# The bias product of a gated graph network with 128 rows in place of 6

## The chip, the cores and the metric

The kernel runs on one core of a Trainium2 chip. The metric is device time in microseconds of one execution, and its median over the runs shown. Engines are named as in the profile: PE is TensorE's matmul, PEld its weight load, DVE is VectorE, ACT is ScalarE, POOL is GpSimd, SP is SyncE.

## The reference

Four graph layers run one after another on 1354 nodes with 256 features, each on relu(layernorm(x)) and each added to x. The third is the one that the change touches, a gated graph network of five steps:

```python
for _ in range(N_STEPS):
    s_in = state @ in_W.T + in_b
    s_out = state @ out_W.T + out_b
    a_in = Af @ s_in
    a_out = AfT @ s_out
    a = jnp.concatenate([a_in, a_out, state], axis=-1)
    r = jax.nn.sigmoid(a @ r_W.T + r_b)
    z = jax.nn.sigmoid(a @ z_W.T + z_b)
    joined = jnp.concatenate([a_in, a_out, r * state], axis=-1)
    h_hat = jnp.tanh(joined @ h_W.T + h_b)
    state = (1.0 - z) * state + z * h_hat
```

The biases in_b and out_b pass through the adjacency, so each node gets them times its number of neighbours. All bias terms of a gate are therefore one small product: coefficients of six rows (three terms, each in a high and a low part) times six rows that hold node degrees and ones.

## The kernel before

The layers are stages of one program, each with its own scope of tiles and semaphores and a barrier behind it. The adjacency is held on chip as 11 row tiles of fp16 (`g.A` and its transpose `g.AT`); here it is symmetric, and the network runs in the variant with one side (`sides` is 1, `M` is 2).

`gate_weights` is the head of the gated network. SP loads the weights. POOL fills small selector tiles (`blhs`, `elhs`, `dlhs`, `dl1`, `one16`), each step counted in `lhs_ok`; PE waits for 13 of these (L1467) before its first product. PE then makes the degree rows in three column chunks (L1472, with one product of a single row at L1475 behind each), which DVE copies into `deg` (L1523); transposes the state into `nm`; makes the bias rows (L1489 with 128 rows, L1491 with one), which DVE splits into high and low parts and writes into `bw` (L1539); and multiplies the input weights into the gate weights `gw` (L1498).

`gated_steps` then runs five steps, four in a loop and the last one written out. The 1354 nodes are columns in three chunks of 512, 512 and 330. In a step PE first sums states over neighbours (`add_up`, L1604, fp16), ACT and DVE bring the sums to fp32r in a high and a low part (`uv`), and `gates` makes six tiles of 128 features per chunk: two for r, two for z, two for h. Each tile is one accumulation in a PSUM bank: first the bias product (L1646), then 6 products on the sums and 6 on the state (L1631); tiles 4 and 5 take the reset state r x state instead, at the end of the chunk (L1655), after a wait for its low part (L1653). In this part the order of PE is

```python
pe.matmul(gate[m][:, 0:w], bw[:, m * 128:(m + 1) * 128], deg[:, a:a + w], start=True, stop=False)
mm = products(gate[m], m, range(M), pair, w, False, False)
if m < 4:
    mm = products(gate[m], m, (M, M + 1), spair, w, False, True)
```

so there are 6 x 3 x 5 = 90 bias products, 60 with 512 columns and 30 with 330. Between chunks PE also transposes the new state back (`turn`, L1668, after a wait for the new state at L1660), and it begins the next step's sums early (`begin`, L1611). ACT makes the sigmoid and tanh from the gate banks (L1719, L1729), DVE the reset state (L1784, L1786), the new state (L1795 to L1799) and the low parts (L1769, L1776, L1812). The order is the one written out for each engine; semaphores hold it together.

Of the kernel before, what the change touches and what calls it, by code (L numbers as in the profile page):

```python
# [4 lines left out]
F32 = mybir.dt.float32  # L5
F32R = mybir.dt.float32r
# [7 lines left out]
N, D = 1354, 256  # L14
# [1361 lines left out]
def gated_graph(nc, g, d):  # L1376

    symmetric = nc.values_load(g.symmetric[0:1, 0:1], min_val=0, max_val=1)
    with nc.If(symmetric == 1):
        gated_network(nc, g, d, "s", 1)  # L1380
    with nc.Else():
        gated_network(nc, g, d, "a", 2)


def gated_network(nc, g, d, tag, sides):

    with ExitStack() as ctx:
        s = Scope(nc, ctx, "ggnn" + tag)
        gw = [s.sb(f"gw{i}", [128, 2 * sides + 2, 3 * D], F32R) for i in range(2)]
        bw = s.sb("bw", [6, 3 * D], F32R)
        deg = s.sb("deg", [6, N], F32R)
        nm = [s.sb(f"nm{i}", [128, NT, D], F16) for i in range(2)]
        gate_weights(nc, g, d, tag, sides, gw, bw, deg, nm)
        gated_steps(nc, g, tag, sides, gw, bw, deg, nm)


def gate_weights(nc, g, d, tag, sides, gw, bw, deg, nm):
# [4 lines left out]
    with ExitStack() as ctx:  # L1407
        s = Scope(nc, ctx, "gate" + tag)
# [9 lines left out]
        first3 = s.sb("first3", [6, 1], F32)  # L1418
        last3 = s.sb("last3", [6, 1], F32)
        bhi = s.sb("bhi", [6, 3 * D], F32R)  # L1420
        blo = s.sb("blo", [6, 3 * D], F32)
        bank = [s.ps(f"bank{i}", [128, 512], F32) for i in range(8)]
        w_in, v, lhs_ok, g_mm, hi_ok, lo_ok, own_ok, b_mm, d_mm, d_ok, turned, nhi, nlo = (
            s.sem(k) for k in ("w_in", "v", "lhs_ok", "g_mm", "hi_ok", "lo_ok", "own_ok", "b_mm", "d_mm", "d_ok",
                               "turned", "nhi", "nlo"))
        block = s.block()
        HALF = 3 * D // 2
        prods = [(side, k, n) for side in range(sides) for k in range(2) for n in range(2)]
# [3 lines left out]
        @block.sync  # L1432
        def _(sp):
            for i, name in enumerate(("in_W", "out_W")):
                sp.dma_start(win[:, i, :, :], d[name].rearrange("(k p) o -> p k o", p=128)).then_inc(w_in, 16)
            for i, name in enumerate(("r_WT", "z_WT", "h_WT")):
                sp.dma_start(wst[:, :, i * D:(i + 1) * D],
                             d[name].rearrange("(k p) o -> p k o", p=128)).then_inc(w_in, 16)
            for i, name in enumerate(("in_b", "out_b")):
                sp.dma_start(bcol[:, i, :], d[name]).then_inc(w_in, 16)  # L1440
            for i, name in enumerate(("r_b", "z_b", "h_b")):
                sp.dma_start(brow[:, i * D:(i + 1) * D], d[name].unsqueeze(0)).then_inc(w_in, 16)

        @block.gpsimd
        def _(pool):
            n = 0
            for m in (blhs, elhs, dlhs, dl1):
                ap = m[:, :, :, :] if m is blhs else m[:, :, :] if m is dlhs else m[:, :]
                n += 1
                pool.memset(ap, 0.0).then_inc(lhs_ok, 1)  # L1450
                pool.wait_ge(lhs_ok, n)
            pool.memset(one16[:, :], 1.0).then_inc(lhs_ok, 1)
            pool.wait_ge(lhs_ok, 5)
            for q in range(2):
                for side in range(2):
                    pool.memset(dlhs[:, side if sides == 2 else 0, side + 3 * q:side + 3 * q + 1], 1.0).then_inc(lhs_ok, 1)
                pool.memset(elhs[:, 2 + 3 * q:3 + 3 * q], 1.0).then_inc(lhs_ok, 1)
                pool.memset(dl1[:, 2 + 3 * q:3 + 3 * q], 1.0).then_inc(lhs_ok, 1)
            pool.wait_ge(w_in, n_in)
            for q in range(2):  # L1460
                for side in range(2):
                    pool.tensor_copy(blhs[:, side, :, side + 3 * q], bcol[:, side, :]).then_inc(lhs_ok, 1)
# [53 lines left out]
        @block.vector  # L1516
        def _(dve):
            c = Chain(dve, v)
            c.done(dve.reduce_sum(first3[:, :], g.ident[0:6, 0:3], AX.X))
            c.step(dve.reduce_sum(last3[:, :], g.ident[0:6, 3:6], AX.X))  # L1520
            for q, (a, w) in enumerate(CHV):
                dve.wait_ge(d_mm, q + 1)
                dve.tensor_copy(deg[:, a:a + w], bank[6 + q % 2][0:6, 0:w]).then_inc(d_ok, 1)  # L1523
            for t in range(NT):
                dve.wait_ge(nhi, t + 1)
                dve.scalar_tensor_tensor(out=nm[1][:, t, :], in0=bank[t % 4][:, 0:D], scalar=STATE_SCALE,
                                         in1=nm[0][:, t, :], op0=ALU.mult, op1=ALU.subtract).then_inc(nlo, 1)
            for k in range(2):
                dve.wait_ge(hi_ok, k + 1)
                dve.tensor_tensor(gw[1][:, own + k, :], wst[:, 4 + k, :], gw[0][:, own + k, :].bitcast(F32),  # L1530
                                  ALU.subtract).then_inc(own_ok, 1)
            for half in range(2):
                cols = slice(half * HALF, (half + 1) * HALF)
                ps = bank[4 + half][0:6, 0:HALF]
                dve.wait_ge(b_mm, half + 1)
                c.step(dve.tensor_copy(bhi[:, cols], ps))
                c.step(dve.tensor_tensor(blo[:, cols], ps, bhi[:, cols].bitcast(F32), ALU.subtract))
                c.step(dve.tensor_scalar(blo[:, cols], blo[:, cols], last3[:, 0:1], None, ALU.mult))
                c.done(dve.scalar_tensor_tensor(out=bw[:, cols], in0=bhi[:, cols].bitcast(F32), scalar=first3[:, 0:1],  # L1539
                                                in1=blo[:, cols], op0=ALU.mult, op1=ALU.add))  # L1540
            for n, (side, k, half) in enumerate(prods):
                dve.wait_ge(hi_ok, n + 3)
                cols = slice(half * HALF, (half + 1) * HALF)
                dve.tensor_tensor(gw[1][:, 2 * side + k, cols], bank[n % 4][:, 0:HALF],
                                  gw[0][:, 2 * side + k, cols].bitcast(F32), ALU.subtract).then_inc(lo_ok, 1)
# [483 lines left out]
```

## Time and profile before

| | |
|---|---|
| median of 3 runs | 1347.38 us (1346.39 to 1347.45) |
| span of the profiled execution | 1341.9 us |
| PE busy | 1121.5 us (84%) |
| DVE busy | 727.4 us (54%) |
| ACT busy | 357.0 us (27%) |
| POOL busy | 177.5 us (13%) |
| granted clock of PE, mean | 0.910 |

The span runs from the first to the last instruction of one execution. For that execution no time is listed but its span; the median of the runs lies 5.5 us above it. Times inside the trace are microseconds from the start of the span. A row of the timeline merges like instructions that follow one another: its first number is the start of the first, its second the time from there to the end of the last.

### The profile page before, as it was taken

How to read it: one execution, taken by the hardware profiler on the slowest of the kernel's cores; microseconds unless marked ns; L12 is line 12 of the kernel's file. 1: busy time of each engine (PE TensorE's matmuls, PEld its weight loads, DVE VectorE, ACT ScalarE, POOL GpSimd, SP SyncE). 2: the span in 40 equal slices, each digit the busy share in tenths (PEclk: the TensorE clock that was granted, in tenths of full speed). 3: DMA queues.
4: the chain of work that ended last, by engine and by line, in shares of the span. 5: the costliest groups of instructions: out<-in, count | busy, mean ns of one | idle time of the engine just before them, and what ended most of it. 6: DMA issues, size and time to landing. Idle time of an engine off the chain costs nothing. (4 is left out here: it accounts for less than half of the span.)

```text
span 1341.9 us, 19594 instructions
## 1 busy us (share of the span) xinstructions
PE 1121.5 (84%) x7618; PEld 835.7 (62%) x7618; DVE 727.4 (54%) x1226; ACT 357.0 (27%) x674; POOL 177.5 (13%) x160
## 2 busy tenths in 40 slices
PE   3699975999995889688999999999999765587763
PEld 3578842888883468363467675666756543486662
DVE  4452357999975460664134232342323245999976
ACT  4242033333325200413222222232222133121111
POOL 1000002346440000310000000000000010323312
PEclk9889987999996789797999999999999888688887
DMA  7000000000000000103000000000000000000001
GB/s 255 15 1 0 1 33 1 1 0 0 0 1 25 1 1 0 37 4 103 0 1 1 0 0 0 0 0 0 0 0 0 2 15 2 1 1 0 0 11 42
DMA packets 14103, 18.72 MB, mean 14 GB/s; under 512 B 3561, under 2 KB 11904, under 8 KB 14026
## 3 DMA queue, kind: packets, MB, share of 16 engines
q1 hardware_dynamic: 13754, 17.46, 3.9%
q8 instruction: 45, 0.74, 0.2%
q14 instruction: 32, 0.26, 0.1%
q10 hardware_dynamic: 272, 0.26, 0.1%
HBM read 16.33 MB, written 1.39 MB: 13 GB/s over the span
## 5 line engine op out<-in xcount | busy, mean ns | idle before, releaser
L1044 DVE SCALAR_TENSOR_TENSOR gat8h_neg<-gat8h_row,gat_hj,g_AT 128x512 f16<-128x512 f32 (+1 forms) x264 | 163.2, 697 | 12.6 <-ACT gat8h_parts L1024 6.8
L945 PE MATMUL gat8h_ag<-gat8h_vv,gat8h_neg 128*128 128x260 f16 x968 | 169.5, 276 | 0.0
L947 PE MATMUL gat8h_ag<-gat8h_vv,g_AT 128*128 128x130 f16 x968 | 168.0, 221 | 0.0
L1044 DVE SCALAR_TENSOR_TENSOR gat3h_neg<-gat3h_row,gat_hj,g_AT 128x640 f16<-128x640 f32 (+1 forms) x176 | 151.2, 942 | 3.3 <-PE gat3h_row L922 3.3
L1631 PE MATMUL steps_gate<-steps_uv,ggnns_gw 128*128 128x512 f32 (+1 forms) x540 | 135.4, 386 | 0.0
L1604 PE MATMUL steps_sums<-g_AT,ggnns_nm 128*128 128x512 f16 (+1 forms) x660 | 129.0, 354 | 2.9 <-PEq L46 1.9
L1631 PEld LDWEIGHTS steps_gate<-steps_uv,ggnns_gw 128*128 128x128 f32 x540 | 90.1, 188 | 30.7 <-issue 19.5
L945 PE MATMUL gat3h_ag<-gat3h_vv,gat3h_neg 128*128 128x132 f16 x968 | 105.7, 237 | 3.4 <-DVE gat3h_neg L1044 3.2
L945 PEld LDWEIGHTS gat8h_ag<-gat8h_vv,gat8h_neg 128*128 128x128 f16 x968 | 94.8, 98 | 19.7 <-issue 2.7
L945 PEld LDWEIGHTS gat3h_ag<-gat3h_vv,gat3h_neg 128*128 128x128 f16 x968 | 99.8, 108 | 8.2 <-DVE gat3h_neg L1044 6.0
L947 PE MATMUL gat3h_ag<-gat3h_vv,g_AT 128*128 128x66 f16 x968 | 104.8, 207 | 0.0
L1604 PEld LDWEIGHTS steps_sums<-g_AT,ggnns_nm 128*128 128x128 f16 x660 | 63.4, 98 | 65.2 <-DVE steps_uv L1769 3.4
L947 PEld LDWEIGHTS gat3h_ag<-gat3h_vv,g_AT 128*128 128x128 f16 x968 | 96.6, 105 | 0.0
L947 PEld LDWEIGHTS gat8h_ag<-gat8h_vv,g_AT 128*128 128x128 f16 x968 | 94.8, 98 | 0.0
L1321 POOL TENSOR_TENSOR g_x<-g_x,l_mb 128x256 f32<-128x256 f32 x22 | 22.8, 1069 | 520.4 <-issue 445.2
L1631 PE MATMUL steps_gate<-steps_st,ggnns_gw 128*128 128x512 f32 (+1 forms) x360 | 83.1, 366 | 0.0
L1631 PEld LDWEIGHTS steps_gate<-steps_st,ggnns_gw 128*128 128x128 f32 x360 | 64.2, 188 | 9.9
L1024 ACT ACTIVATE gat8h_parts<-gat8h_ag 128x260 f32<-128x260 f32 x88 | 33.8, 384 | 112.1 <-PE gat8h_ag L947 112.1
L1769 DVE SCALAR_TENSOR_TENSOR steps_uv<-steps_sums,steps_uv 128x512 fp32r<-128x512 f32 (+1 forms) x30 | 18.9, 629 | 70.9 <-ACT steps_uv L1703 69.9
L1089 PE MATMUL gat1h_ag<-l_val,gat1h_pt 128*128 128x257 f32 x242 | 55.6, 395 | 0.7 <-DVE gat1h_pt L1107 0.7
L1795 DVE TENSOR_TENSOR steps_rsf<-steps_rsf,g_hT 128x1024 f32<-128x1024 f32 (+1 forms) x15 | 16.5, 1100 | 70.3 <-ACT steps_rsf L1729 70.3
L412 PE MATMUL cosl_ag<-cos_wh,cosl_pt 128*128 128x257 f32 x242 | 53.0, 380 | 1.8 <-DVE g_x L470 1.8
(332 smaller groups left out, 1673.4 us busy)
## 6 DMA issues: line engine op xcount, KB each, us to landing
load_stage<-in_adj_dram SPq DMA_DIRECT2D x10, 677.0 KB, 10.7
g_x<-in_x_dram SPq DMA_DIRECT2D x1, 1280.0 KB
out_dram<-g_x SPq DMA_DIRECT2D x10, 128.0 KB
l_mw<-in_L_lin_dram SPq DMA_DIRECT2D x2, 512.0 KB, 3.9
gates_wst<-in_r_WT_dram SPq DMA_DIRECT2D x1, 768.0 KB
gates_wst<-in_z_WT_dram SPq DMA_DIRECT2D x1, 768.0 KB
gates_wst<-in_h_WT_dram SPq DMA_DIRECT2D x1, 768.0 KB
l_aw<-in_L_W_dram SPq DMA_DIRECT2D x1, 512.0 KB, 3.7
```

The costliest lines, as they stand in the source:

```text
L412: mm = pe.matmul(ag[r % 4][:, 0:D + 1], pt[c][:, t, off:off + 128], wh[:, t, :], start=t == 0, stop=t == NT - 1)
L945: pe.matmul(out, neg[e % MB][c][:, t, off:off + 128], vv[e][:, t, 0:4, :], start=t == 0, stop=False)
L947: mm = pe.matmul(out[:, 2 * V1:4 * V1], g.AT[:, t, (a + i) * 128:(a + i + 1) * 128], vv[e][:, t, 4:6, :], start=False, stop=t == NT - 1)
L1024: act.activation(parts[e][:, a:a + k, :, :], ag[n % NB][:, 0:k * 4 * V1].rearrange("p (i q o) -> p i q o", q=4, o=V1), ACT.Copy).then_inc( ...
L1044: dve.scalar_tensor_tensor(out=neg[e % MB][c][:, t, :], in0=row[c][:, :, :].rearrange("p q i -> p (q i)")[:, 0:wd], scalar=hj[:, t, bass.d ...
L1089: mm = pe.matmul(ag[r % NB][:, 0:V1], pt[c][:, t, (r % 4) * 128:(r % 4 + 1) * 128], b.val[:, t, :], start=t == 0, stop=t == NT - 1)
L1321: pool.tensor_tensor(g.x[:, t, :], g.x[:, t, :], b2[:, :], ALU.add).then_inc(xb_ok, 1)
L1604: mm = pe.matmul(sums[number[("sum", c, m)] % 2][:, 0:w], nm[p][:, t, f * 128:(f + 1) * 128], adj[:, t, a:a + w], start=t + p == 0, stop=t ...
L1631: mm = pe.matmul(out[:, 0:w], wp[:, k, col], x, start=start and n == 1, stop=stop and n == 3 * len(ks))
L1769: dve.scalar_tensor_tensor(out=uv[c % 2][1][:, m, 0:w], in0=sums[n % 2][:, 0:w], scalar=1.0 / STATE_SCALE, in1=uv[c % 2][0][:, m, 0:w].bit ...
L1795: dve.tensor_tensor(ht[:, :, 0:w], ht[:, :, 0:w], old, ALU.subtract).then_inc(upd, 1)
```

## The change

The tiles `bw` and `deg` get 128 partitions in place of 6. GpSimd fills both with zero at the start of the head of the stage, before its other fills. VectorE writes the six rows in use as before, after a wait for the fills. The bias product at L1646 is not edited; as its operands have grown, it now contracts over 128 rows, of which 122 are zero.

```diff
-        bw = s.sb("bw", [6, 3 * D], F32R)
-        deg = s.sb("deg", [6, N], F32R)
+        bw = s.sb("bw", [128, 3 * D], F32R)
+        deg = s.sb("deg", [128, N], F32R)
...
-        w_in, v, lhs_ok, g_mm, hi_ok, lo_ok, own_ok, b_mm, d_mm, d_ok, turned, nhi, nlo = (
+        w_in, v, lhs_ok, g_mm, hi_ok, lo_ok, own_ok, b_mm, d_mm, d_ok, turned, nhi, nlo, rest_zero = (
...
         def _(pool):
+            pool.memset(deg[:, :].bitcast(F32), 0.0).then_inc(rest_zero, 1)
+            pool.memset(bw[:, :].bitcast(F32), 0.0).then_inc(rest_zero, 1)
             n = 0
...
+            dve.wait_ge(rest_zero, 2)
             for q, (a, w) in enumerate(CHV):
                 dve.wait_ge(d_mm, q + 1)
-                dve.tensor_copy(deg[:, a:a + w], bank[6 + q % 2][0:6, 0:w]).then_inc(d_ok, 1)
+                dve.tensor_copy(deg[0:6, a:a + w], bank[6 + q % 2][0:6, 0:w]).then_inc(d_ok, 1)
...
-                c.done(dve.scalar_tensor_tensor(out=bw[:, cols], in0=bhi[:, cols].bitcast(F32), scalar=first3[:, 0:1],
+                c.done(dve.scalar_tensor_tensor(out=bw[0:6, cols], in0=bhi[:, cols].bitcast(F32), scalar=first3[:, 0:1],
```

## Rows read from the trace of the kernel before

**Rows 1.** The head of the profile's page.

```profile
span 1341.9 us, 19594 instructions
```

**Rows 2.** Busy time by stretch: engines, granted clock, share of DMA, GB/s.

```profile
core 0: us, PE busy (x) PEld busy (x) DVE busy (x) ACT busy (x) POOL busy (x), PEclk, DMA share, GB/s
...
614.30:619.00 4.70, 4.70 (x12) 1.28 (x12) 0.00 (x0) 0.00 (x0) 0.00 (x0) 0.58 0.82 251
619.00:627.40 8.40, 8.12 (x47) 4.14 (x46) 4.72 (x12) 3.13 (x10) 0.55 (x4) 1.00 0.61 197
...
666.00:1059.00 393.00, 392.19 (x1831) 266.56 (x1830) 126.04 (x137) 106.35 (x173) 0.00 (x0) 1.00 0.00 0
```

**Rows 3.** Timeline of PE in a chunk of 512: start, time, instruction.

```profile
782.39 0.49 PE L1646 MATMUL steps_gate<-ggnns_deg,ggnns_bw 6*128 6x512 f32 x1
...
785.79 0.49 PE L1646 MATMUL steps_gate<-ggnns_deg,ggnns_bw 6*128 6x512 f32 x1
...
794.02 2.91 PE L1631 MATMUL steps_gate<-steps_rs,ggnns_gw 128*128 128x512 f32 x12
```

**Rows 4.** Groups by line and shape, PE: count, busy us, mean ns, idle.

```profile
L1631 PE MATMUL steps_gate<-steps_rs,ggnns_gw 128*128 128x512 f32 x120 | 29.1, 392 | 0.0
...
L1631 PE MATMUL steps_gate<-steps_rs,ggnns_gw 128*128 128x330 f32 x60 | 10.0, 315 | 0.0
```

**Rows 5.** Timeline of the weight loads in that chunk; idle time before in brackets.

```profile
782.39 0.18 PEld L1646 LDWEIGHTS steps_gate<-ggnns_deg,ggnns_bw 6*128 6x128 f32 x1 [0.36 <-issue]
782.81 1.24 PEld L1631 LDWEIGHTS steps_gate<-steps_uv,ggnns_gw 128*128 128x128 f32 x6 [0.24 <-issue]
...
793.79 2.70 PEld L1631 LDWEIGHTS steps_gate<-steps_rs,ggnns_gw 128*128 128x128 f32 x12
```

**Rows 6.** Waits of the weight loads, 646 to 1059 us: total, times, longest.

```profile
PEld steps_gate L1646 <- issue: 26.9, 86, 0.4
PEld steps_gate L1631 <- issue: 19.5, 90, 0.2
```

**Rows 7.** Timeline of the weight loads in the head, at the one-row products.

```profile
629.35 0.09 PEld L1489 LDWEIGHTS gates_bank<-gates_wst,gates_blhs 128*6 128x6 f32 x1 [0.23 <-issue]
630.08 0.09 PEld L1491 LDWEIGHTS gates_bank<-gates_brow,gates_elhs 1*6 1x6 f32 x2 [0.65 <-issue]
630.82 0.09 PEld L1489 LDWEIGHTS gates_bank<-gates_wst,gates_blhs 128*6 128x6 f32 x2 [0.65 <-issue]
```

**Rows 8.** Timeline of PE in a chunk of 330.

```profile
799.23 0.41 PE L1646 MATMUL steps_gate<-ggnns_deg,ggnns_bw 6*128 6x330 f32 x1
...
801.60 0.41 PE L1646 MATMUL steps_gate<-ggnns_deg,ggnns_bw 6*128 6x330 f32 x1
...
810.02 2.00 PE L1631 MATMUL steps_gate<-steps_rs,ggnns_gw 128*128 128x330 f32 x12
```

**Rows 9.** Groups by line and shape, POOL: two fills of fp32.

```profile
L711 POOL MEMSET gat_row<- 40x1408 f32 x2 | 2.5, 1264 | 170.8 <-POOLq L46 170.8
...
L112 POOL MEMSET g_ident<- 128x128 f32 x1 | 0.2, 204 | 0.1
```

**Rows 10.** Timeline of the head, POOL and PE.

```profile
612.67 0.12 POOL L1450 MEMSET gates_blhs<- 128x24 f32 x1 [29.59 <-POOLq L46]
...
614.27 4.50 PE L1472 MATMUL gates_bank<-g_AT,gates_dlhs 128*6 128x512 f16 x11 [3.33 <-POOL gates_dl L1458]
...
625.24 0.55 POOL L1462 COPY gates_blhs<-gates_bcol 128x2 f32<-128x2 f32 x4 [11.03 <-DMA gates_brow<-in_h_b_dram]
...
627.41 2.75 PE L1489 MATMUL gates_bank<-gates_wst,gates_blhs 128*6 128x384 f32 x8
```

**Rows 11.** Timeline of DVE and PE at the end of a step.

```profile
803.86 0.85 DVE L1786 TENSOR_TENSOR steps_rs<-steps_rsf,steps_rs 128x660 fp32r<-128x660 f32 x1 [0.82 <-ACT steps_rs L1722]
...
807.51 1.29 DVE L1812 SCALAR_TENSOR_TENSOR ggnns_nm<-steps_sums,ggnns_nm 128x512 f16<-128x512 f32 x2 [2.81 <-ACT ggnns_nm L1740]
...
811.86 0.39 PE L1604 MATMUL steps_sums<-g_AT,ggnns_nm 128*128 128x512 f16 x1
```

More of the change, by code:

```diff
@@ L1422, in gate_weights @@
         bank = [s.ps(f"bank{i}", [128, 512], F32) for i in range(8)]
-        w_in, v, lhs_ok, g_mm, hi_ok, lo_ok, own_ok, b_mm, d_mm, d_ok, turned, nhi, nlo = (
+        w_in, v, lhs_ok, g_mm, hi_ok, lo_ok, own_ok, b_mm, d_mm, d_ok, turned, nhi, nlo, rest_zero = (
             s.sem(k) for k in ("w_in", "v", "lhs_ok", "g_mm", "hi_ok", "lo_ok", "own_ok", "b_mm", "d_mm", "d_ok",
-                               "turned", "nhi", "nlo"))
+                               "turned", "nhi", "nlo", "rest_zero"))
         block = s.block()
```

## The prediction

> **What bounds the kernel now.** The page gives a span of 1341.9 us [rows 1] and shares of busy time; these are averages over many stages with different limits, so I went on to single stretches. From 666 to 1059 us the kernel runs the gated steps, and TensorE is busy for 392.2 of 393.0 us at a granted clock of 1.00, with VectorE at a third and ScalarE at a quarter [rows 2]. In this stage TensorE sets the end, and every microsecond taken from its stream comes off the kernel as long as no wait takes its place. Being busy is not being at its best, though, so I looked at the stream itself, product by product.
>
> The products of one gate tile come in a group of 13: one bias product (`L1646`, 6 rows), then 12 with 128 rows (`L1631`). On the timeline of TensorE one bias product starts at 782.39 and the next at 785.79 [rows 3], so a 512-column group takes 3.40 us. The twelve reset products at 794.02 run as one unbroken train of 2.91 us, across a change of gate tile and of accumulator [rows 3]; less the last one's own 0.39 us [rows 4] that is 2.52 us for 11 steps, 0.23 us a product. Thirteen at that pitch would take 2.99 us. So each group loses 0.41 us somewhere.
>
> The weight loads show where. Inside the train the loads follow one another with almost no pause: 12 in 2.70 us, each under the product ahead of it [rows 5]. Around the bias product they stop: its load starts only after 0.36 us of idle time, together with its own product (782.39 in both views), and the next 128-row load idles another 0.24 us and starts when the bias product has nearly gone through [rows 3, 5]. Neither pause has a releaser; both are put down to issue, 26.9 us in 86 cases before `L1646` and 19.5 us in 90 cases before `L1631` [rows 6]. No other engine is waited for.
>
> Why there? The second pause precedes an ordinary gate product with no semaphore wait in front of it, so a wait is not the cause. A new accumulator is not: the reset train passes from gate tile 4 to 5 without a break. What changes at exactly these two places is the number of rows, 128 to 6 and back. The same happens elsewhere: in the head of the stage the one-row products of `L1491`, among 128-row products of `L1489`, have 0.65 us of load idle time on either side, where 128-row loads have 0.23 between themselves [rows 7].
>
> **The change part by part.** *90 bias products with 128 rows (60 of 512 columns, 30 of 330).* If the row count is what stops the loads, the bias load can go under the product ahead and the next load under the bias product, and a group takes 13 pitches. For 512 columns that saves 3.40 - 2.99 = 0.41 us. For 330 columns a group takes 801.60 - 799.23 = 2.37 us; the reset train is 12 in 2.00 us, less the last one's 0.315, over 11 steps: 0.153 us a product, 1.99 for 13, and 0.38 us saved [rows 4, 8]. Groups that begin after sums or transposes lose about as much: they have the same two row changes. Sum: 60 x 0.41 + 30 x 0.38 = 24.6 + 11.4 = 36.0 us. The bias product with 128 rows has no row of its own; its price is bounded below by the pitch of the 128-row products (saving 36.0) and above by what it costs now (saving 0). I take the first, since in type, columns and row count it is then the same as the products beside it. Its load is then one like those of the train, 12 of which fit into 2.70 us under their products [rows 5].
>
> *The page that speaks against it.* The loads of the reset train [rows 5] start under products that use all 128 rows, as they do themselves. The Trainium skill, page "TensorE: Matmul & The Clock Gate", section "The mechanism" (of Part 3), says that loads overlap with products in flight "only when row_grp differs", that is when the two use other row groups of the array. By that rule a 128-row bias load would still wait, and the sum would be a saving of nothing; the trace does not agree with it, since 12 loads of one row count go through in 2.70 us without a pause.
>
> *Two zero fills on GpSimd, ahead of everything it does in the head of the stage.* They are 1354 and 768 elements a partition. The nearest fills are 1408 elements in 1.264 us and 128 in 0.204 us [rows 9]: 0.83 ns an element, so 1.22 + 0.73 = 1.95 us. The small fills queued behind them release TensorE: GpSimd starts at 612.67 and TensorE at 614.27, having waited 3.33 us for the last of them [rows 10]. So TensorE's whole head moves by 1.95 us. Nothing further on hides this: the next thing from outside, the loaded biases, is ready at 625.24 plus 0.55 us of copies, but TensorE only comes to its product at 627.41 [rows 10]; it is later than its data already. The clock decides how much of it counts: TensorE runs its first products at the low level (0.58 on average to 619.00, 1.00 after that [rows 2]). If the clock rises at the same moment as now, 1.95 us of half speed is spared and the fills cost about 1.0; if it stays low for another stretch as long as the first train (4.50 us [rows 10]), half of that is added and they cost 4.2. I take 1.95, the plain shift.
>
> *VectorE's wait for the two fills* stands before its copy of the first degree chunk. The fills end at 612.67 + 1.95 = 614.6, and the chunk cannot come before TensorE's first train of 4.50 us is through: nothing. VectorE's copies write 6 rows as before. The wider tiles cost no time. One more semaphore to clear: nothing that I can see in a row.
>
> *What a faster TensorE could run into.* At most four bias products lie between a producer's last input and its use, so a cover shrinks by at most 1.6 us. In the last chunk of a step, where products are shortest, the low half of the reset state is ready at 803.86 + 0.85 = 804.71 and its products start at 810.02 [rows 8, 11]: 5.3 us. The turned tiles are ready at 807.51 + 1.29 = 808.80, and the next step's sums start at 811.86: 3.1 us, with two bias products between [rows 11]. Both stay covered by more than 2 us.
>
> *Sum.* The profiled execution spans 1341.9 us [rows 1], and the median of the runs, 1347.4, is 5.5 above it, which I leave as it is. Span: 1341.9 - 36.0 + 1.95 = 1307.9. Time: 1347.4 - 36.0 + 1.95 = 1313.4.
>
> **The rivals.** *(a) Half of it.* Only one of the two pauses goes, for example because the first product of a new accumulator with this operand still waits for the stream ahead, or a wait behind the 2 to 5 us covers takes some back. The two pauses are of like size, so about 18 us are left: 1347.4 - 18 + 1.95 = 1331.4. Against it: the unbroken reset train [rows 3, 5].
>
> *(b) The change does not do what it says: the pause belongs to this product, not to its row count.* Then the fills are all that is added: 1347.4 + 1.95 = 1349.4, within 0.2% of now. For it: no row shows a 128-row product with these operands. Against it: the pause behind the bias product, which holds back a plain gate load. (By the rule of the page on the clock gate, cited above, the time would come out here too.)
>
> *(c) Slower, by the late start of the head.* The place is TensorE's first train at 614.27; the fills cost up to 4.2 us there if the clock stays low for longer. It decides only if the pauses give back less than about 1.5 us, so with (b) as its condition: 1347.4 + 4.2 = 1351.6. Against it stand 36 us on the other side.
>
> *(d) The denser stream makes the clock fall in the steps.* At the low level a product takes twice as long, so the 36 us would be lost after 72 us at that level in about 357 us, and the kernel would be slower beyond. The clock is 1.00 throughout the stage now, with trains of sums that have no pauses at all; I see nothing for it.
>
> **How the numbers follow.** The forecast gets 0.85, (a) 0.08, (b) 0.04, (c) 0.02, (d) 0.01. The forecast's own range: fills from 1.0 to 4.2, pitch of the bias product by 0.02 us up or down (1.8 us in 90), a microsecond for later clock changes that fall otherwise: 1310.5 to 1318. With the forecast at 0.85 the range for 8 in 10 needs little beyond that; I take 1310.5 to 1320, which takes in the case that a tenth to a sixth of the pauses stays. About 0.2% (2.7 us) is what a measurement can tell from no change: faster 0.85 + 0.08 = 0.93, same 0.04, slower 0.03.
>
> **What would show it.** Right: no idle time is noted before `L1646` and the `L1631` load behind it; a 512-column group takes 2.99 us and a 330-column group 1.99; the bias load starts before its product; the steps take 36 us less with TensorE still busy for over 99%; GpSimd has two fills of 1.2 and 0.7 us, and TensorE's head starts 1.95 us later. Wrong: pauses of 0.2 to 0.4 us still stand beside `L1646`; new waits for ScalarE or VectorE appear in front of `L1653`, `L1660` or `L1611`; or a granted clock below 1.00 in the steps.

## The result and the profile after

The median falls from 1347.41 to 1313.05 us (4 runs each): a ratio of 0.9745, interval 0.972 to 0.977, 34.4 us. The profiled execution spans 1310.8 us, at a mean granted clock of 0.906. Line numbers behind the edit move by two or three: the bias product is now L1649, the gate products L1634, the sums L1607, the transposes L1671, the low half of the reset state L1789, the turned tiles L1815.

Busy time by stretch, in the columns of [rows 2]: first the head of the gated network, then its five steps, then all that follows.

```profile
core 0: us, PE busy (x) PEld busy (x) DVE busy (x) ACT busy (x) POOL busy (x), PEclk, DMA share, GB/s
612.50:649.00 36.50, 30.89 (x110) 12.88 (x110) 14.15 (x30) 7.06 (x17) 3.63 (x19) 0.91 0.26 80
649.00:1025.50 376.50, 375.48 (x1918) 278.96 (x1918) 129.27 (x141) 108.74 (x178) 0.00 (x0) 1.00 0.00 0
1025.50:1310.80 285.30, 172.30 (x2172) 146.69 (x2172) 213.76 (x337) 57.53 (x123) 66.56 (x68) 0.80 0.03 9
```

The same three stretches of the kernel before, cut at the same instructions:

```profile
612.70:646.70 34.00, 30.27 (x110) 12.88 (x110) 14.15 (x30) 7.06 (x17) 1.77 (x17) 0.92 0.28 85
646.70:1059.20 412.50, 411.49 (x1918) 275.02 (x1918) 129.34 (x141) 109.20 (x178) 0.00 (x0) 1.00 0.00 0
1059.20:1341.90 282.70, 173.44 (x2172) 147.53 (x2172) 213.87 (x337) 57.52 (x123) 66.54 (x68) 0.80 0.03 9
```

The steps hold the gain: 412.5 to 376.5, 36.0 us, with the same 1918 products, TensorE busy for 99.7% and the clock at 1.00. The head is 2.5 us longer. What follows, unedited, took 2.6 us longer in this execution. One wait of TensorE holds more than that, the one at the start of the last graph layer (`gat3p_ag`, L719): 13.1 us before, 16.5 after. In the profiles of the ten experiments below it took 14.3 to 15.9 us and the whole stretch 283.9 to 289.3; `pairs6`, which has neither the wide tiles nor the fills, took 14.6 and 283.9. So the 2.6 us is not put down to the change; why this wait varies stays open.

The spans differ by 31.1 us, the medians by 34.4. Every run listed for this case takes 1.8 us longer than its own span, so the profiled execution before, of which only the span is on record, took about 1343.7 us, 3.7 less than the median of its kernel; the profiled one after, 1312.59, is 0.5 below its own.

TensorE's timeline in a chunk of 512, as in [rows 3]:

```profile
747.11 0.40 PE L1649 MATMUL steps_gate<-ggnns_deg,ggnns_bw 128*128 128x512 f32 x1
...
750.11 0.39 PE L1649 MATMUL steps_gate<-ggnns_deg,ggnns_bw 128*128 128x512 f32 x1
...
759.39 2.91 PE L1634 MATMUL steps_gate<-steps_rs,ggnns_gw 128*128 128x512 f32 x12
```

A group, one bias product and its 12 gate products, takes 3.00 us where it took 3.40; the reset train is the same 2.91 us. The weight loads in that chunk, as in [rows 5]:

```profile
746.88 0.19 PEld L1649 LDWEIGHTS steps_gate<-ggnns_deg,ggnns_bw 128*128 128x128 f32 x1
747.11 1.36 PEld L1634 LDWEIGHTS steps_gate<-steps_uv,ggnns_gw 128*128 128x128 f32 x6
```

The idle times of 0.36 and 0.24 us are gone. The bias load now starts 0.23 us ahead of its product, and the next load starts together with the bias product, under it. In the chunk of 330, as in [rows 8]:

```profile
789.07 0.31 PE L1649 MATMUL steps_gate<-ggnns_deg,ggnns_bw 128*128 128x330 f32 x1
...
791.04 0.31 PE L1649 MATMUL steps_gate<-ggnns_deg,ggnns_bw 128*128 128x330 f32 x1
...
798.01 2.00 PE L1634 MATMUL steps_gate<-steps_rs,ggnns_gw 128*128 128x330 f32 x12
```

1.97 us a group, from 2.37. The waits of the loads in the steps, as in [rows 6]:

```profile
PEld steps_sums L1607 <- DVE steps_uv L1772: 3.4, 5, 0.7
PEld steps_sums L1607 <- POOLq L1593: 2.5, 1, 2.5
PEld steps_sums L1607 <- issue: 1.4, 5, 0.3
PEld steps_gate L1671 <- DVE g_hT L1802: 0.8, 4, 0.2
```

The two lines that headed this view, 26.9 and 19.5 us, are not in it any more, and no wait has come in: the four that are left stood behind them before, with the same values. The covers (the time between an operand's being ready and its use) shrank and held: the producers and users of [rows 11] are now

```profile
793.58 0.85 DVE L1789 TENSOR_TENSOR steps_rs<-steps_rsf,steps_rs 128x660 fp32r<-128x660 f32 x1 [0.83 <-ACT steps_rs L1725]
796.27 1.29 DVE L1815 SCALAR_TENSOR_TENSOR ggnns_nm<-steps_sums,ggnns_nm 128x512 f16<-128x512 f32 x2 [1.84 <-ACT ggnns_nm L1743]
...
799.85 3.41 PE L1607 MATMUL steps_sums<-g_AT,ggnns_nm 128*128 128x512 f16 x15
```

so 3.6 us are left to the reset products at 798.01, and 2.3 us to the sums, which start at 799.85. The timeline of the head, GpSimd and TensorE, as in [rows 10]:

```profile
612.48 1.23 POOL L1446 MEMSET ggnns_deg<- 128x1354 f32 x1 [29.43 <-POOLq L46]
613.64 0.74 POOL L1447 MEMSET ggnns_bw<- 128x768 f32 x1
614.32 0.12 POOL L1452 MEMSET gates_blhs<- 128x24 f32 x1
...
615.92 4.85 PE L1474 MATMUL gates_bank<-g_AT,gates_dlhs 128*6 128x512 f16 x11 [5.17 <-POOL gates_dl L1460]
```

### The profile page after: what moved, and what is told of

Its sections match the earlier page's. It is cut to its first block and busy times, and to the rows that moved or that the text cites. A ratio compares the mean times of both kernels' runs of the same rounds, so it can differ in the third digit from the quotient of the medians.

```text
span 1310.8 us, 19596 instructions
## 1 busy us (share of the span) xinstructions
PE 1085.6 (83%) x7618; PEld 838.1 (64%) x7618; DVE 727.4 (55%) x1226; ACT 356.8 (27%) x674; POOL 179.5 (14%) x162
## 5 line engine op out<-in xcount | busy, mean ns | idle before, releaser
L1607 PE MATMUL steps_sums<-g_AT,ggnns_nm 128*128 128x512 f16 (+1 forms) x660 | 129.0, 354 | 2.9 <-PEq L46 1.9
L1634 PE MATMUL steps_gate<-steps_uv,ggnns_gw 128*128 128x512 f32 (+1 forms) x540 | 124.9, 367 | 0.0
L1634 PEld LDWEIGHTS steps_gate<-steps_uv,ggnns_gw 128*128 128x128 f32 x540 | 96.0, 188 | 15.3
L1607 PEld LDWEIGHTS steps_sums<-g_AT,ggnns_nm 128*128 128x128 f16 x660 | 63.3, 98 | 65.2 <-DVE steps_uv L1772 3.4
L1634 PE MATMUL steps_gate<-steps_st,ggnns_gw 128*128 128x512 f32 (+1 forms) x360 | 83.2, 366 | 0.0
L1634 PEld LDWEIGHTS steps_gate<-steps_st,ggnns_gw 128*128 128x128 f32 x360 | 64.2, 189 | 9.9
L1772 DVE SCALAR_TENSOR_TENSOR steps_uv<-steps_sums,steps_uv 128x512 fp32r<-128x512 f32 (+1 forms) x30 | 18.9, 629 | 71.0 <-ACT steps_uv L1706 69.9
L1089 PEld LDWEIGHTS gat1h_ag<-l_val,gat1h_pt 128*128 128x128 f32 x242 | 47.7, 197 | 8.6 <-DVE gat1h_pt L1107 1.5
```

The lines of the kernel that those rows point to most:

```text
L1089: mm = pe.matmul(ag[r % NB][:, 0:V1], pt[c][:, t, (r % 4) * 128:(r % 4 + 1) * 128], b.val[:, t, :], start=t == 0, stop=t == NT - 1)
L1607: mm = pe.matmul(sums[number[("sum", c, m)] % 2][:, 0:w], nm[p][:, t, f * 128:(f + 1) * 128], adj[:, t, a:a + w], start=t + p == 0, stop=t ...
L1634: mm = pe.matmul(out[:, 0:w], wp[:, k, col], x, start=start and n == 1, stop=stop and n == 3 * len(ks))
L1772: dve.scalar_tensor_tensor(out=uv[c % 2][1][:, m, 0:w], in0=sums[n % 2][:, 0:w], scalar=1.0 / STATE_SCALE, in1=uv[c % 2][0][:, m, 0:w].bit ...
```

## The experiments

`fills_only`, `pairs6`, `no_bias` and `rows32` were timed in alternation with the kernel before (median there 1348.51 us), and so were the three of group 5 (1347.37 us); the ratios are to these. `rows64`, `rows72` and `rows96` are single runs beside one run of it (1345.4 us), so there the steps decide and not the time. "Steps" is the stretch of the five steps in the profile, the steadiest measure: 412.5 us before, 376.5 after.

**1. Is it the row count, or the wide tiles?** `fills_only` is the changed kernel, with its wide tiles and fills, but the product reads only six rows.

```diff
-pe.matmul(gate[m][:, 0:w], bw[:, m * 128:(m + 1) * 128], deg[:, a:a + w], start=True, stop=False)
+pe.matmul(gate[m][:, 0:w], bw[0:6, m * 128:(m + 1) * 128], deg[0:6, a:a + w], start=True, stop=False)
```

> The wide tiles and the zero fills stay, but the bias product reads only the six rows in use. Theory S (the switch of the row count between neighbouring products stops the weight loads): all pauses come back, and the fills cost their shift of the head, some 2.2 us: 1349.6 us, with 26.9 + 19.5 us of idle time of the weight loads beside the bias product. Rival W (the gain comes from the wide tiles or where they lie, not from the contraction): 1313 us, no pauses.

Measured: 1349.74 us, ratio 1.0016 (1.000 to 1.0031); steps 412.6 us. Waits of the loads in the steps:

```profile
PEld steps_gate L1649 <- issue: 26.9, 86, 0.4
PEld steps_gate L1634 <- issue: 19.5, 90, 0.2
```

Both pauses are back, equal to the tenth of a microsecond. The gain comes from contracting over more rows and not from the wide tiles. Without it the fills are a small loss: its head took 36.6 us, as after, while the ratio of the times hardly stands clear of 1.

**2. The change of the row count, or the product of few rows?** `pairs6` is the kernel of before with the bias products of two gate tiles back to back.

```diff
-pe.wait_ge(gate_out, 6 * G + m + 1)
-pe.matmul(gate[m][:, 0:w], bw[:, m * 128:(m + 1) * 128], deg[:, a:a + w], start=True, stop=False)
+if m % 2 == 0:
+    pe.wait_ge(gate_out, 6 * G + m + 2)
+    for n in (m, m + 1):
+        pe.matmul(gate[n][:, 0:w], bw[:, n * 128:(n + 1) * 128], deg[:, a:a + w],
+                  start=True, stop=False)
```

> The kernel of before, six rows, but the bias products of two gate tiles are issued back to back, so that the row count changes 2 x 45 times in place of 2 x 90. Theory S (each change of the row count costs): about half of the 36 us comes back, 1347.4 - 18 = 1329 us, and no pause stands between the two products of a pair. Rival P (a product of few rows costs this by itself, whatever stands beside it): no gain, 1347 us.

Measured: 1327.82 us, ratio 0.9844 (0.9819 to 0.9868); steps 393.8 us, 18.7 less than before. Timeline of its weight loads, then its waits in the steps:

```profile
755.10 0.29 PEld L1648 LDWEIGHTS steps_gate<-ggnns_deg,ggnns_bw 6*128 6x128 f32 x2 [0.36 <-issue]
755.76 1.23 PEld L1631 LDWEIGHTS steps_gate<-steps_uv,ggnns_gw 128*128 128x128 f32 x6 [0.36 <-issue]
757.02 1.34 PEld L1631 LDWEIGHTS steps_gate<-steps_st,ggnns_gw 128*128 128x128 f32 x6
758.39 1.34 PEld L1631 LDWEIGHTS steps_gate<-steps_uv,ggnns_gw 128*128 128x128 f32 x6
```

```profile
PEld steps_gate L1631 <- issue: 13.9, 45, 0.4
PEld steps_gate L1648 <- issue: 13.0, 41, 0.4
```

There is no pause between the two six-row loads (both within 0.29 us), and none in front of the second tile's 128-row loads at 758.39, which now follow 128-row loads. Half the changes, half the loss: a product of few rows is not slow by itself. Rival P falls.

**3. What does the 128-row bias product still cost?** `no_bias` leaves the 90 products out, so its result lacks the biases.

```diff
-pe.matmul(gate[m][:, 0:w], bw[:, m * 128:(m + 1) * 128], deg[:, a:a + w], start=True, stop=False)
-mm = products(gate[m], m, range(M), pair, w, False, False)
+mm = products(gate[m], m, range(M), pair, w, True, False)
```

> The changed kernel without its 90 bias products in the steps; the first product on the sums opens each accumulation. This leaves the bias terms out of the result. Theory S says that a 128-row bias product now costs one plain step of the stream, 0.230 us with 512 columns and 0.153 with 330: 60 x 0.230 + 30 x 0.153 = 18.4 us, so 1313.0 - 18.4 = 1294.6 us. Rival H (a hidden part of the pause is still paid at each product): lower, 1290 us or less.

Measured: 1296.43 us, ratio 0.9621 (0.960 to 0.9642); steps 357.6 us, 18.9 less than after, against 18.4 from the pitch. What is left of the bias product is its plain pitch (the time from the start of one product to the start of the next), to within half a microsecond in 90 products; no sizeable part of the pause hides in it, and rival H falls. The medians differ by only 16.6 us, but the runs of each kernel lie several us apart (1294.1 to 1297.4 here, 1310.0 to 1318.3 after).

**4. How many rows count as 128?** The changed kernel with 32, 64, 72 and 96 rows in place of 128.

```diff
-bw = s.sb("bw", [128, 3 * D], F32R)
-deg = s.sb("deg", [128, N], F32R)
+bw = s.sb("bw", [R, 3 * D], F32R)
+deg = s.sb("deg", [R, N], F32R)
```

> As the changed kernel, but both tiles have 32 rows, 26 of them zero. Theory S: 32 rows are still another row count than 128, so all pauses stay, 1349.6 us (before, plus the fills' shift). Rival F (six rows are an odd, unaligned number, and a full block of 32 would do): 1313 us.

> As the changed kernel, with 64 rows. Theory S, strict (any row count other than the neighbours' stops the loads): pauses stay, about 1349 us. Theory Q (the loss is paid by rows: what is missing to 128 in steps of 32): pauses stay here, perhaps smaller. Theory M (there are few sizes, and what is above 64 rows counts as 128): pauses stay here too.

> As the changed kernel, with 72 rows. Strict S: pauses stay, about 1349 us. Theory M (above 64 rows counts as 128): no pauses, about 1313 us. If only the first block of 32 rows matters: 1349.

> As the changed kernel, with 96 rows, three blocks of 32. Strict S: pauses stay, about 1349 us. Theory M (above 64 rows counts as 128): no pauses, about 1313 us. A theory by which all four blocks of 32 must be in use: pauses stay, about 1349 us.

| rows | time, us | steps, us |
|---|---|---|
| 6 (`fills_only`) | 1349.74 | 412.6 |
| 32 | 1349.57, ratio 1.0008 (0.9989 to 1.0027) | 412.5 |
| 64 | 1351.68 (one run) | 412.2 |
| 72 | 1314.30 (one run) | 377.0 |
| 96 | 1311.42 (one run) | 377.1 |
| 128 (after) | 1313.05 | 376.5 |

Timelines of the weight loads with 64 rows and with 72:

```profile
760.02 0.18 PEld L1649 LDWEIGHTS steps_gate<-ggnns_deg,ggnns_bw 64*128 64x128 f32 x1 [0.36 <-issue]
760.45 1.22 PEld L1634 LDWEIGHTS steps_gate<-steps_uv,ggnns_gw 128*128 128x128 f32 x6 [0.25 <-issue]
```

```profile
748.82 0.19 PEld L1649 LDWEIGHTS steps_gate<-ggnns_deg,ggnns_bw 72*128 72x128 f32 x1
749.04 1.35 PEld L1634 LDWEIGHTS steps_gate<-steps_uv,ggnns_gw 128*128 128x128 f32 x6
```

The loss does not shrink with the rows: it is whole at 64 and gone at 72. Theory M held. Theory Q, a loss paid by the missing rows, falls, and so do the two that go by blocks of 32 rows and my strict reading, by which any other row count stops the loads. Beside products of 128 rows, one of 72 or more behaves as one of 128 and one of 64 or fewer does not; where between 64 and 72 the step lies was not tried.

**5. The fills, and a better version.** `after_again` repeats the changed kernel, `fills_late` moves the two fills behind the small ones that release TensorE:

```diff
-pool.memset(deg[:, :].bitcast(F32), 0.0).then_inc(rest_zero, 1)
-pool.memset(bw[:, :].bitcast(F32), 0.0).then_inc(rest_zero, 1)
 n = 0
...
+pool.memset(deg[:, :].bitcast(F32), 0.0).then_inc(rest_zero, 1)
+pool.memset(bw[:, :].bitcast(F32), 0.0).then_inc(rest_zero, 1)
 pool.wait_ge(w_in, n_in)
```

and `head_rows`, with its fills late too, gives the one-row products of the head 128 rows as well:

```diff
-brow = s.sb("brow", [1, 3 * D], F32)
+brow = s.sb("brow", [128, 3 * D], F32)
...
-elhs = s.sb("elhs", [1, 6], F32)
+elhs = s.sb("elhs", [128, 6], F32)
...
-dl1 = s.sb("dl1", [1, 6], F16)
-one16 = s.sb("one16", [1, 512], F16)
+dl1 = s.sb("dl1", [128, 6], F16)
+one16 = s.sb("one16", [128, 512], F16)
...
+sp.wait_ge(brow_zero, 1)
 for i, name in enumerate(("r_b", "z_b", "h_b")):
...
+pool.memset(brow[:, :], 0.0).then_inc(brow_zero, 1)
```

> The changed kernel once more, beside the next two: 1313 us, ratio to before 0.9745.

> The changed kernel, but the two zero fills stand behind the small fills that release TensorE, in the time in which GpSimd waits for the loaded biases. If the fills' price is the shift of TensorE's head (2.3 us between the two traces): 1313.0 - 2.2 = 1310.8 us, and TensorE's head starts at 1.6 us behind GpSimd's again. If the head is late for another reason, or the wait for the fills now holds VectorE's first copy: 1313 us.

> Fills late as in the run before, and the one-row products of the head (three at the degrees, two at the bias rows) contract over 128 rows too, zero beyond the first, with one more fill. Theory S says that these pauses go as well: on either side 0.65 - 0.23 us at two products with 384 columns and about 0.3 us at three others, some 2.5 us in all: 1310.8 - 2.5 = 1308.3 us. If the pauses there have another cause: 1310.8 us.

| kernel | time, us | ratio to before | head, us | steps, us |
|---|---|---|---|---|
| `after_again` | 1313.58 | 0.9752 (0.9727 to 0.9777) | 36.6 | 376.7 |
| `fills_late` | 1310.06 | 0.9717 (0.9692 to 0.9742) | 33.8 | 376.8 |
| `head_rows` | 1310.34 | 0.9729 (0.9713 to 0.9746) | 33.1 | 376.5 |

`fills_late`, timeline of the head:

```profile
613.76 0.12 POOL L1450 MEMSET gates_blhs<- 128x24 f32 x1 [29.19 <-POOLq L46]
...
615.24 1.25 POOL L1459 MEMSET ggnns_deg<- 128x1354 f32 x1
615.36 4.22 PE L1474 MATMUL gates_bank<-g_AT,gates_dlhs 128*6 128x512 f16 x11 [3.33 <-POOL gates_dl L1458]
616.40 0.76 POOL L1460 MEMSET ggnns_bw<- 128x768 f32 x1
```

TensorE starts 1.60 us behind GpSimd again, the fills run under its first train, and the head is as short as before. The median is 3.5 us lower than that of `after_again`; the intervals of the two still overlap, so the profile shows this more firmly than the times do.

`head_rows` missed its size. The pauses of the loads went; around the first of the 128-row `L1495`, formerly one row and 0.65 us, its loads stand in an even train:

```profile
624.18 0.09 PEld L1493 LDWEIGHTS gates_bank<-gates_wst,gates_blhs 128*6 128x6 f32 x1 [0.23 <-issue]
624.51 0.09 PEld L1495 LDWEIGHTS gates_bank<-gates_brow,gates_elhs 128*6 128x6 f32 x1 [0.23 <-issue]
624.83 0.09 PEld L1495 LDWEIGHTS gates_bank<-gates_brow,gates_elhs 128*6 128x6 f32 x1 [0.23 <-issue]
625.15 0.09 PEld L1493 LDWEIGHTS gates_bank<-gates_wst,gates_blhs 128*6 128x6 f32 x1 [0.23 <-issue]
```

But the head became only 0.7 us shorter, not 2.5, and the total does not tell the two kernels apart: by it alone, 1310.34 against an expected 1308.3 or 1310.8, these pauses would seem to have another cause. I had taken idle time of the weight loads for time on the path. TensorE's own timeline shows the difference, first in `fills_late`, then in `head_rows`:

```profile
628.22 2.75 PE L1491 MATMUL gates_bank<-gates_wst,gates_blhs 128*6 128x384 f32 x8
...
631.63 2.75 PE L1491 MATMUL gates_bank<-gates_wst,gates_blhs 128*6 128x384 f32 x8
```

```profile
622.25 2.75 PE L1493 MATMUL gates_bank<-gates_wst,gates_blhs 128*6 128x384 f32 x8
...
625.47 2.74 PE L1493 MATMUL gates_bank<-gates_wst,gates_blhs 128*6 128x384 f32 x8
```

Eight products and the two of one row behind them took 3.41 us and now take 3.22. That is 0.19 us, where the idle times beside the two one-row products, 0.65 less 0.23 on either side, had promised 0.84.

## Why the prediction was right

**The size of the pause.** Right: 36.0 us predicted, 36.0 measured in the steps. The groups came to 3.00 and 1.97 us against the 2.99 and 1.99 read from the reset trains. That the sum agrees to the tenth is luck: 2.99 is 13 times the rounded pitch of 0.23 (unrounded, the working gives 2.98 and a sum of 36.8 us), and by the groups shown the two parts are 24.0 and 12.0 us, not 24.6 and 11.4. What carried it was comparing a group with an unbroken train on the same engine, not adding up idle times: the idle times beside the bias product are 46.4 us [rows 6], because steady loads have small gaps too (loads of 0.19 us at the pitch of 0.23) and a load that starts late can still catch up. Where I added idle times, in `head_rows`, I was out by a factor of more than three.

**The cause.** Right that it is the row count and that it is the change, not the product: `fills_only` brings all of it back, `pairs6` halves it. Too narrow in one point, which the sum did not need: the row counts need not be equal, since 72 rows do as well as 128. The Trainium skill, page "TensorEngine Tiling (Array Packing)", names row tiles of 32, 64 and 128 rows (section "Available Configurations") and says that changing the tiling mode, as opposed to the tile, drains TensorE (section "Key Properties"). The runs agree with such classes of rows: among products of 128, those of 6, 32 and 64 rows cost the same (steps of 412.6, 412.5 and 412.2 us), those of 72 and 96 next to nothing (377.0 and 377.1, against 376.5). That a product of 64 rows or fewer is a change of mode, and that a drain is what stops the loads, is argued from that page of the Trainium skill and not shown: the traces show only that each load beside the bias product starts no earlier than 0.07 us before the end that the profile gives for the product ahead [rows 3, 5].

**The page that spoke against it.** What the Trainium skill states on its page "TensorE: Matmul & The Clock Gate", section "The mechanism", that loads overlap with products in flight only where row groups differ, is not borne out here: the 128-row bias load starts 0.23 us ahead of its product, under one of 128 rows.

**The fills.** Right in kind, mis-sized: 1.95 us predicted, 2.5 measured in the head. The fills themselves are as read (1.23 + 0.74 us), and TensorE starts 3.44 us behind GpSimd in place of 1.60, a shift of 1.84. The rest, 0.6 us, falls behind that start. There the granted clock stood at 0.50, the lower of its two levels, until 5.3 us after TensorE's first product had started (621.2, and at 1.00 from 621.5 on); before, it stood there for 3.9 us (until 618.2, and at 1.00 from 618.5 on). So the first train took 4.85 us in place of 4.50 [rows 10], and the one-row product behind it held the stream for 0.52 in place of 0.30. The prediction had named this possibility, priced it at up to 2.25 us and then left it out of its sum. It was no chance of one execution: in all eight profiles of kernels that fill first, that train took 4.85 or 4.86 us. `fills_late` takes the whole of it away, so both the shift and the late clock hang on the order of GpSimd's fills; why the clock rises when it does stays open.

**What could have come in its place.** Nothing did. The covers lost 1.7 us (1.6 had been allowed for) and 0.8 us, and kept 3.6 and 2.3. VectorE's wait for the fills cost nothing, since they end at 614.38 and TensorE's first train at 620.77; the granted clock stayed at 1.00, the upper level, in the steps.

**The sum.** -36.0 + 2.5 = -33.5 us by the profile, against 34.4 in the medians and 34.1 forecast; the changed kernel's runs lie between 1310.0 and 1318.3, so the last microsecond is not resolved. The forecast of the span, 1307.9, missed by 2.9 us: it was taken from a span that lay 5.5 us below the median, and only 1.8 of these are in every run. The ends of the forecast's own range are drawn in a little, too: its terms added in full make 1309.6 to 1318.4.

## What to carry to other kernels

When TensorE sets the pace and a product of few rows (biases, a small correction) stands among products of 128 rows, look at the weight loads on both sides of it: if they pause, fill the small product up with zero rows to the row count of its neighbours, which here saved 0.4 us each time; if that can't be done, put the small products next to one another, which here brought half of it. Price such a pause by the pitch of an unbroken train, not by the idle time of the weight loads. Put the fills that the padding needs behind whatever another engine is waiting for.

## What was unexpected of the hardware

The loss has a step and no slope: the five steps take 412.2 us with 64 rows, 377.0 with 72. And it is larger than the plain price of the product that causes it: a 6-row bias product of 512 columns took 0.64 us of its group (3.40 less 12 pitches of 0.23), while with 128 rows it takes 0.24 (3.00 less the same 12), so 0.40 was loss.
